# Reordered first phase, and the softmax sums of the second inverted on GpSimd

### Which function is being tuned?

```python
xn = layernorm(x)                                # x: 4 x 1024 x 128, f32
q, k, v = split(xn @ W_qkv + b_qkv)              # 16 heads of width 8
bias = slopes[:, None, None] * minimum(idx[None, :] - idx[:, None], 0)
w = softmax(q @ k.T / sqrt(8) + bias)            # 1024 x 1024 for each head and batch
attn = (w @ v) @ W_proj + b_proj
scores = softmax(xn @ gate_w.T + gate_b)         # 8 experts, the top 2 taken
for e in range(8):                               # gate_e = count(top_i == e) * sum(top_v)
    inter = xn @ wi.T + bi + (xn @ lora_A[e].T) @ lora_B[e].T
    ffn += gate_e[..., None] * (relu(inter) @ wo.T + bo)
out = x + attn + ffn
```

### What was edited?

In the first phase VectorE's row sums, means and inverse root of group 3 and the norm of chunk `c + 3` move to later places in its order; ScalarE's squares of that group are spread in another way over chunk 1; the two banks of chunk 1's queries and keys are exchanged; and TensorE executes four matmuls on constants at its start. In the second phase GpSimd computes the inverses of the softmax sums, for all groups but the last, as a power of -1 followed by one Newton step (four operations on 128 x 48 elements), and the reciprocal on VectorE goes. The last group is still inverted on VectorE.

```diff
@@ -155,7 +155,8 @@
             ratio = tmp("ratio", [P, TILES])
             root = tmp("root", [P, TILES])
             shifted = tmp("shifted_bits", [P, TILES], I32)
-            warm = tmp("warm", [P, 2])
+            warm = tmp("warm", [P, P])
+            warmed = tmp("warmed", [P, 1])
 
             GROUPS = (slice(0, CT), slice(CT, NT), slice(NT, 2 * NT), slice(2 * NT, TILES))
             s_x = [sem(f"x_loaded{k}") for k in range(len(GROUPS))]
@@ -295,7 +296,7 @@
                 load_x(3)
 
             def start_vector(dve):
-                nc.vector.memset(warm[:, 0:1], 1.0).then_inc(s_warm, 1)
+                nc.vector.memset(warm[:, :], 1.0).then_inc(s_warm, 1)
                 row_sums(dve, 0)
                 means(dve, 0)
                 row_sums(dve, 1)
@@ -306,7 +307,7 @@
             def start_scalar(act):
 
                 act.wait_ge(s_warm, 1)
-                nc.scalar.activation(warm[:, 1:2], warm[:, 0:1], ACT.Sqrt)
+                nc.scalar.activation(warmed[:, :], warm[:, 0:1], ACT.Sqrt)
                 square(act, 0)
                 root_of(act, 0)
                 square(act, 1)
@@ -315,9 +316,17 @@
             def load_exp(act):
 
                 act.wait_ge(s_root, 3)
-                nc.scalar.activation(warm[:, 1:2], warm[:, 0:1], ACT.Exp)
+                nc.scalar.activation(warmed[:, :], warm[:, 0:1], ACT.Exp)
+
+            def run_up(pe):
+
+                pe.wait_ge(s_warm, 1)
+                for _ in range(4):
+                    nc.tensor.matmul(psum[:, 7, :].rearrange("p (n w) -> p n w", n=CT), warm[:, :],
+                                     warm[:, :].unsqueeze(1).to_broadcast([P, CT, P]), start=True, stop=True)
 
             norms = Steps()
+            norms.run_up = run_up
             norms.load_exp = load_exp
             norms.load, norms.start_vector, norms.start_scalar = load, start_vector, start_scalar
             norms.blank_values = blank_values
@@ -620,8 +629,8 @@
     MASK_BANKS = (3, 4)
     SWAPPED, SHIFTED = 12, 14
     LAST_SPLIT = {(CHUNKS - 2, 6 + 3 * n): (n // 3, n % 3) for n in range(6)}
-    LATE_SQUARES = {(0, 2, 0): range(2 * NT, 2 * NT + 2), (1, 0, 0): range(2 * NT + 12, 2 * NT + 14),
-                    (1, 0, 1): range(2 * NT + 14, TILES)}
+    LATE_SQUARES = {(1, 0): range(2 * NT, 2 * NT + 2), (1, 1): range(2 * NT + 2, 2 * NT + 3),
+                    (1, 2): range(2 * NT + 3, 2 * NT + 5), (1, 4): range(2 * NT + 5, TILES)}
     PICK, SUMS = 14, 4
 
     def early(c):
@@ -638,7 +647,7 @@
 
     def qk_bank(c, j):
 
-        return FIRST_QK_BANKS[j] if c == 0 else QK_BANKS[j]
+        return FIRST_QK_BANKS[j] if c == 0 else QK_BANKS[1 - j] if c == 1 else QK_BANKS[j]
 
     def x_bank(c):
 
@@ -714,11 +723,11 @@
         def queries_keys(c, par):
 
             pe.wait_ge(xt_copied, c + 1)
-            if c == 1:
-                pe.wait_ge(qk_copied, 1)
-            elif c >= 2:
+            if c >= 2:
                 pe.wait_ge(vx_copied, (c - 1) * CT + (CT if c == 2 else 3))
             for j, w in enumerate((wq, wk)):
+                if c == 1 and j == 1:
+                    pe.wait_ge(qk_copied, 1)
                 nc.tensor.matmul(psum[:, qk_bank(c, j), :], w[:, :], xnT[:, par], start=True,
                                  stop=True).then_inc(qk_ready, 1)
 
@@ -729,7 +738,7 @@
                 pe.wait_ge(mt_copied, 2 * c)
             for n in range(CT):
                 if c == 1 and n == 3:
-                    pe.wait_ge(qk_copied, 3)
+                    pe.wait_ge(qk_copied, 4)
                 elif c == 1:
                     pe.wait_ge(vx_copied, n + 1)
                 elif c >= 2 and n == 2:
@@ -810,6 +819,7 @@
                 last = output_tile(c, n)
             last.then_inc(y_ready, 1)
 
+        norms.run_up(pe)
         norms.wait_front(pe)
         turn_x(0, 0)
         values_loras(0, 0)
@@ -912,8 +922,8 @@
                     wait(act, hid_ready, c * NF + f + k - 1)
                     nc.scalar.activation(relu[:, k, 0], psum[:, 6 + k, :], ACT.Relu,
                                          bias=bcol[:, BI + f + k:BI + f + k + 1]).then_inc(in1_used, 1)
-                    if (c, f, k) in LATE_SQUARES:
-                        norms.square(act, 3, LATE_SQUARES[c, f, k])
+                    if k == 0 and (c, f) in LATE_SQUARES:
+                        norms.square(act, 3, LATE_SQUARES[c, f])
                 if c == CHUNKS - 1 and f == 2:
                     steps.copy_maxima(act, 0, 0, MAXIMA_BANK)
                 for k in range(2):
@@ -922,6 +932,8 @@
                                          bias=bcol[:, BI + f + k:BI + f + k + 1]).then_inc(in2_used, 1)
                 if f == 0 and c + 1 < CHUNKS:
                     gate(c + 1)
+                    if (c, 1) in LATE_SQUARES:
+                        norms.square(act, 3, LATE_SQUARES[c, 1])
                 elif f == 0:
                     gate_bias(c, par)
             if c + 2 < CHUNKS:
@@ -937,8 +949,8 @@
                 norms.make_constants(act)
             if c + 1 < CHUNKS:
                 gate_bias(c, par)
-            if c == 0:
-                norms.square(act, 3, range(2 * NT + 2, 2 * NT + 12))
+            if (c, NF) in LATE_SQUARES:
+                norms.square(act, 3, LATE_SQUARES[c, NF])
 
         norms.start_scalar(act)
         copy_x(0, 0)
@@ -1064,8 +1076,6 @@
         norm(2, 0)
         choose(1, 1)
         gate_sum(0, 0)
-        norms.row_sums(dve, 3)
-        norms.means(dve, 3)
         split_qk(0, 0)
 
         halves = iter(FIRST_HALVES)
@@ -1077,20 +1087,21 @@
                     steps.reduce_half(dve, *half)
                     if (c, n) in LAST_SPLIT:
                         split_step(CHUNKS - 1, (CHUNKS - 1) % 2, *LAST_SPLIT[c, n])
-            if c + 3 < CHUNKS and c != 1:
-                norm(c + 3, 1 - par)
             if c + 1 < CHUNKS:
                 gate_sum(c + 1, 1 - par)
-            if c == 1:
-                norms.rsqrt(dve, 3)
-                norm(c + 3, 1 - par)
             if c + 2 < CHUNKS:
                 copy_products(c + 2, par)
                 choose(c + 2, par)
+            if c == 0:
+                norms.row_sums(dve, 3)
+                norms.means(dve, 3)
+                split_qk(1, 1)
             if c + 1 < CHUNKS:
                 add_output(dve, c, par)
-            if c == 0:
-                split_qk(1, 1)
+            if c == 1:
+                norms.rsqrt(dve, 3)
+            if c + 3 < CHUNKS:
+                norm(c + 3, 1 - par)
             if c + 3 < CHUNKS:
                 split_qk(c + 2, par)
         for c in range(CHUNKS):
@@ -1152,6 +1163,11 @@
     y_cols = tmp("y_cols", [P, CHUNK])
     y_turned = tmp("y_turned", [P, 4, CT, RING * YW])
     y_inv = tmp("y_inv", [P, 4 * CT, RING])
+    y_guess = tmp("y_guess", [P, 4 * CT, RING])
+    y_miss = tmp("y_miss", [P, 2, 4 * CT, RING])
+    minus_one = tmp("minus_one", [P, 4 * CT, RING])
+    two = tmp("two", [P, 4 * CT, RING])
+    constants_set = sem("inverse_constants")
     turned = tmp("turned", [P, 2, CHUNK])
     s_ready, d_ready = steps.s_ready, steps.d_ready
     e_ready = sem("exponentials")
@@ -1162,6 +1178,7 @@
     y_copied = sem("y_copied")
     yt_ready = sem("y_t_in_psum")
     y_inverse = sem("y_inverse")
+    y_guessed = sem("y_inverse_chain")
     turn_ready = sem("heads_t_in_psum")
     turn_copied = sem("heads_t_copied")
     last_copied = sem("last_heads_t_copied")
@@ -1265,6 +1282,18 @@
         sp.wait_ge(stored, 16 * CHUNKS)
 
     def pool_program(pool):
+        def invert_on_pool(g):
+
+            sums = y_turned[:, :, :, :].rearrange("p g q (u w) -> p (g q) u w", w=YW)[:, :, :, D]
+            pool.wait_ge(yt_copied, g + 1)
+            nc.gpsimd.tensor_tensor(y_guess[:, :, :], sums, minus_one[:, :, :], ALU.pow).then_inc(y_guessed, 1)
+            pool.wait_ge(y_guessed, g * 3 + 1)
+            nc.gpsimd.tensor_tensor(y_miss[:, 0], y_guess[:, :, :], sums, ALU.mult).then_inc(y_guessed, 1)
+            pool.wait_ge(y_guessed, g * 3 + 2)
+            nc.gpsimd.tensor_tensor(y_miss[:, 1], two[:, :, :], y_miss[:, 0], ALU.subtract).then_inc(y_guessed, 1)
+            pool.wait_ge(y_guessed, g * 3 + 3)
+            nc.gpsimd.tensor_tensor(y_inv[:, :, :], y_guess[:, :, :], y_miss[:, 1], ALU.mult).then_inc(y_inverse, 1)
+
         def body(t, v):
             u, slot = number(t, v), slot_of(v)
             for i in range(NT):
@@ -1280,7 +1309,11 @@
                 if i == NT // 2 and not beyond(t, v + 1):
                     steps.part_maxima(pool, t, v + 1)
                 if i == 5 and begins(v) and v:
+                    invert_on_pool(earlier(t, v))
                     norm_y(pool, nc.gpsimd.tensor_tensor, earlier(t, v))
+        nc.gpsimd.memset(minus_one[:, :, :], -1.0).then_inc(constants_set, 1)
+        nc.gpsimd.memset(two[:, :, :], 2.0).then_inc(constants_set, 1)
+        pool.wait_ge(constants_set, 2)
         units(body, pool)
 
     def pe_program(pe):
@@ -1500,8 +1533,6 @@
```

(2 more changed lines are left out.)

### What did one profiled run look like?

How to read it: one execution, slowest core, us unless ns; L and a number is a source line. 1 busy time by engine, 2 the same in 40 slices (tenths; PEclk the granted TensorE clock), 3 DMA queues, 4 the chain that set the end, 5 groups by cost and what they waited for, 6 DMA issues and landing times.

```text
span 839.1 us, 24647 instructions
## 1 busy us (share of the span) xinstructions
PE 810.2 (97%) x8492; PEld 361.4 (43%) x8492; DVE 768.1 (92%) x1473; ACT 616.0 (73%) x808; POOL 321.4 (38%) x542
## 2 busy tenths in 40 slices
PE   5888999999999999999999999999999999999998
PEld 3445565444444434434344434344444343444445
DVE  6988785898999999999999999999999999999933
ACT  6663555336788788788888787887888788787884
POOL 1443555343333334333333334334333333343341
PEclk9999999999999999999999999999999999999999
DMA  6238433020111111111111111111111111112002
GB/s 178 66 98 198 112 92 83 2 75 2 42 42 42 43 44 46 56 52 43 45 40 40 40 40 40 40 40 40 40 40 41 41 40 48 53 46 54 3 27 77
DMA packets 42037, 46.02 MB, mean 55 GB/s; under 512 B 7516, under 2 KB 30812, under 8 KB 41992
## 3 DMA queue, kind: packets, MB, share of 16 engines
q1 hardware_dynamic: 41992, 45.43, 19.8%
HBM read 30.33 MB, written 14.68 MB: 54 GB/s over the span
## 4 chain that ended last, share of the span: by engine, by line
PE 91%; DVE 4%; issue 1%; ACT 1%; DMA 1%; SPq 1%; POOL 0%; DVEq 0%; POOLq 0%; ACTq 0%
PE psum L1346 34%; PE psum L450 21%; PE psum L1314 17%; PE psum L800 3%; PE psum L779 3%; PE psum L771 2%; PE psum L765 2%; PE psum L739 1%; PE psum L722 1%; PE psum L1382 1%; DVE res L980 1%; PE psum L1357 1%; SPq L1118 1%; PE psum L528 1%; PE psum L749 1%
## 5 line engine op out<-in xcount | busy, mean ns | idle before, releaser
L487 DVE TENSOR_REDUCE negmax<-psum 128x1 f32<-128x512 f32 x976 | 589.9, 683 | 7.4 <-PE psum L450 7.3
L1456 ACT ACTIVATE probs<-psum 128x1024 f32<-128x1024 f32 x512 | 497.2, 1022 | 120.6 <-PE psum L1314 120.3
L1277 POOL TENSOR_TENSOR probs<-probs,factor 128x256 f32<-128x256 f32 x256 | 187.1, 731 | 382.6 <-ACT probs L1456 382.5
L1346 PE MATMUL psum<-probs,v_stage 128*32 128x256 f32 x4096 | 324.3, 391 | 1.0 <-issue 0.6
L450 PE MATMUL psum<-k_stage,q_stage 63*128 63x128 bf16 (+7 forms) x1792 | 245.2, 289 | 1.6 <-DVE negmax L472 0.6
L1314 PE MATMUL psum<-q_stage,k_stage 63*128 63x128 bf16 (+7 forms) x1792 | 217.2, 287 | 2.4 <-issue 1.4
L450 PEld LDWEIGHTS psum<-k_stage,q_stage 63*128 63x128 bf16 (+1 forms) x1792 | 110.9, 94 | 154.3 <-issue 94.7
L1346 PEld LDWEIGHTS psum<-probs,v_stage 128*32 128x32 f32 x4096 | 82.0, 108 | 117.0 <-issue 109.9
L1314 PEld LDWEIGHTS psum<-q_stage,k_stage 63*128 63x128 bf16 (+1 forms) x1792 | 80.9, 94 | 113.4 <-ACT probs L1456 88.2
L681 POOL TENSOR_TENSOR hid<-relu 128x512 f32<-128x512 f32 x32 | 42.5, 1343 | 72.3 <-ACT relu L921 71.9
L913 ACT ACTIVATE relu<-psum,bcol 128x512 f32<-128x512 f32 x32 | 22.0, 687 | 58.9 <-PE psum L771 58.9
(11 more groups left out here) (99 smaller groups left out, 460.0 us busy)
## 6 DMA issues: line engine op xcount, KB each, us to landing
k_stage<-k_parts SPq DMA_DIRECT2D x64, 192.0 KB
q_parts<-parts SPq DMA_DIRECT2D x48, 128.0 KB, 2.4
k_parts<-parts SPq DMA_DIRECT2D x48, 128.0 KB, 2.4
q_stage<-q_parts SPq DMA_DIRECT2D x64, 96.0 KB
factor<-in_factors SPq DMA_DIRECT2D x32, 128.0 KB, 2.5
k_stage<-in_k_rows SPq DMA_DIRECT2D x64, 48.0 KB
out<-acc SPq DMA_DIRECT2D x8, 256.0 KB, 2.3
q_stage<-in_const_rows SPq DMA_DIRECT2D x64, 6.0 KB
```

The costliest lines, as they stand in the source:

```text
L487: nc.vector.tensor_reduce(negmax[:, slot_of(v), j, a, h:h + 1], psum[:, bank, :], AX_X, ALU.max, negate=True).then_inc(half_used, 1)
L1277: nc.gpsimd.tensor_tensor(tile, tile, factor[:, slot], ALU.mult).then_inc(d_ready, 1)
L1346: ins = nc.tensor.matmul(y_ps[g:g + VP, cols], v_stage[:, slot, i, a, :], probs[:, (2 * i + c) % PROBS, a, cols], start=(i == 0 and begins ...
L1456: nc.scalar.activation(probs[:, n % PROBS], psum[:, bank:bank + 2, :], ACT.Exp).then_inc(e_ready, 1)
```

### What were the times without the change?

| what | value |
|---|---|
| median of 3 runs | 840.66 us (838.75 to 842.42) |
| profiled execution | 840.92 us, span 839.1 us |
| TensorE busy | 810.2 us (97%) |
| VectorE busy | 768.1 us (92%) |
| ScalarE busy | 616.0 us (73%) |
| GpSimd busy | 321.4 us (38%) |
| second phase begins | about 190 us |

### What happened to the run time?

The edit cost 10.1% of the run time.

The changed kernel takes 926.48 us (923.68 to 927.73), the one before 839.84 us beside it: ratio 1.1009, 95% interval 1.0992 to 1.1026. The forecast was 828 us, so it missed by 98 us and on the wrong side.

What follows compares the result with a forecast made beforehand. The prediction held VectorE to pace the second phase, although TensorE showed 198.88 us busy. From 840.7 us it took 11 us for the first phase and 2 us for the inverses: 827.7, rounded to 828 us, range 822.5 to 834.5 us.

Steps and rivals of the forecast that it cites:

- a product is used two steps after GpSimd writes it, which covers a few microseconds: Second phase: slack of GpSimd's diagonal products before use, taken to hide the power's unknown price; nothing counted for it.
- other side: Second phase: ten power calls each delay weighting 1.5 us (15 us), front gains only 5; near 851 us; slower given 0.03.
- what VectorE's reciprocals are worth: Second phase: ten of eleven VectorE inverses of 0.443 us go; at most 4.4 us, 2 counted.
- the front: First phase: reordered VectorE and ScalarE work, recovered clock and matmuls at the start together save 11 us.
- 8.5 of the 10.1 us of waits: First phase, 20 to 80 us: TensorE's waits for VectorE's copies (5.3 us) and ScalarE's rectified tiles (4.8 us); 8.5 us go.
- The early matmuls: Kernel start: extra matmuls lift the first eight value matmuls from 3.89 to 1.94 us; 1 us counted, squares hiding part.
- The slow output matmuls of the second chunk: First phase, 40 to 80 us: clock of 0.91 follows waits; 32 output matmuls, 5.36 against 3.73 us, give 1.5 us back.

### Why was the prediction wrong?

**The main cause.** The power that GpSimd computes on 128 x 48 elements takes 8.06 us, and stands in GpSimd's order ahead of the diagonal products that TensorE needs for the weighting. Each of ten calls stops TensorE for about 7.5 us (75.1 us in all), and behind the stop TensorE works at a granted clock of 0.50 until it is back at 1.00, some 5.5 us later. With a product in the power's place, which leaves the inverses out, the kernel took 835.04 us instead of 926.48 us; with the full power, cut in six pieces between the diagonal products, it took 835.99 us. So some 90 us (926.5 - 836.0) is the price of one long instruction ahead of urgent ones in an engine's order, and not of the power's total work.

**The step that failed: "a product is used two steps after GpSimd writes it, which covers a few microseconds".** With this the forecast put nothing on the power in its sum. The way of reasoning was right, both sizes were not. The slack was taken as a few microseconds without reading it. TensorE stops at 269.95 us, 1.7 us behind the time at which the diagonal product would have started, and that product needs 0.73 us itself, which leaves about 0.9 us. And the power, set beside operations of 0.22 us, costs 161 ns for each element of a partition. No row of before shows its price, and that alone should have forbidden a chance of 0.03 for a slower kernel: the stall is only 0.55 us shorter than the power (8.06 - 7.51), and was again with a power on half of the elements and a product on the rest in its place (4.42 - 3.86), so by an estimate from both any price over some 0.6 us in this place reaches TensorE, ten times; a product of 0.31 us there stopped it nowhere. The forecast's own other side had the mechanism (ten calls that hold up the weighting), but with 1.5 us a call where some 9.1 us was measured (68.3 us for three units against 59.2 us with the product). The Trainium skill's "GPSIMD Engine Reference", 3.1 Elementwise, gives 4,497 ns for an addition of two operands of 2,048 elements, 2.2 ns an element; an estimate from that page would be 0.1 us for 48 elements and a dispatch. The product here (0.31 us) is of that size, the power is not, and the measurement decides: a power is not such an operation.

**The term left out: the clock behind a stall.** Against the kernel with a product, the span grew by 93.9 us (924.5 - 830.6). Waits for GpSimd are 75.1 us of it, and 19.1 us are longer busy time of TensorE (828.4 - 809.3) for the same matmuls, near 1.9 us a stall. With the power on half of the elements the ten waits fell to 38.6 us, but the longer busy time stayed, 21.5 us: a stall of 3.9 us costs as much in clock as one of 7.5 us. That the slower clock makes that busy time is read from the stretches at 0.50; no run held the clock up through a stall to separate it.

**Right in size: what VectorE's reciprocals are worth.** The forecast counted 2 us, at most 4.4 us, because it held VectorE to pace the second phase. Three units take 59.4 us in the kernel before and 59.5 us with only the new first phase; without the reciprocal they take 59.2 us with a product in the power's place and 59.1 us with the power in six pieces ((813.1 - 280.9) / 9). That is 2 to 4 us over ten groups. Time saved when VectorE does less fits the reason given, but TensorE was busy almost without a gap as well, and no run changed its load.

**Less than half of it came: the front.** The forecast gave 11 us for the changes of the first phase. They gain 4.7 us in the trace, and about 3.5 us in the timed runs with the inverses back on VectorE (838.59 us against 841.71 us). One trace is a rough measure of it: in the five profiled kernels with this first phase the first matmul of the scores starts between 186.6 and 190.3 us, against 193.4 us in the one trace of before. TensorE's waits from 10 to 190 us in the changed kernel show what became of "8.5 of the 10.1 us of waits" (who for whom: total us, times, longest):

```profile
PE psum L748 <- DVE xa L984: 3.9, 2, 2.0
PE psum L720 <- DVE xn L240: 3.6, 1, 3.6
...
PE psum L788 <- ACT relu L923: 0.5, 2, 0.3
```

The waits for ScalarE nearly went, as forecast, from 4.8 to 0.5 us (0.5 to 2.3 us in the five traces). Those for VectorE's copies only went from 5.3 to 3.9 us (2.8 to 5.0), and a new one of 3.6 us came (1.2 to 4.0): chunk 3's norm had been moved too, behind the splits and the output addition, and ended late. This move was not in the sum. VectorE's order of time in the changed kernel, and GpSimd's beside it:

```profile
52.85 4.85 DVE L240 TENSOR_SCALAR xn<-acc,negmean,rstd 128x128 f32<-128x128 f32 x4
...
90.92 1.11 DVE L240 TENSOR_SCALAR xn<-acc,negmean,rstd 128x128 f32<-128x128 f32 x4
```
```profile
52.77 1.05 POOL L679 TENSOR_TENSOR masked<-xa,swap 128x512 f32<-128x512 f32 x1
53.91 2.48 POOL L690 TENSOR_TENSOR hid<-relu 128x512 f32<-128x512 f32 x2
56.35 1.26 POOL L663 TENSOR_TENSOR acc<-acc,brow 128x512 f32<-128x512 f32 x1
```

The four instructions of this norm take 4.85 us where GpSimd works without a pause, and those of a later chunk 1.11 us, where GpSimd is idle; in the kernel before chunk 3's took 2.06 us. In its new place that norm met more of GpSimd's work. With the same first phase and the inverses back on VectorE, GpSimd paused for 0.40 us at this point, the norm took 2.77 us, and TensorE waited 1.2 us for it instead of 3.6 us:

```profile
52.98 2.77 DVE L240 TENSOR_SCALAR xn<-acc,negmean,rstd 128x128 f32<-128x128 f32 x4
```

The Trainium skill ("SBUF — State Buffer", Who interferes with whom) has VectorE and GpSimd share one pair of ports, which one instruction holds to its end, with VectorE's `tensor_scalar` among those that may want it. The trace agrees in the stretch (4.85 us with no pause of GpSimd, 2.77 us with one); no run took GpSimd's work away to show it. How the missing gain divides between that norm and the rest was not tried.

The early matmuls were to lift the first eight value matmuls from 3.89 to 1.94 us, and 1 us was counted for it. They went to 3.62 us only: the early ones ended 1.36 us before the first real matmul, and the granted clock is 0.50 from 10 to 12 us. The 1 us came, but most of it by another way, and that was luck: the turning matmuls (L711, now L720) on either side of them went from 1.08 and 1.00 us to 0.63 and 0.60 us, and the first matmul of the queries starts at 14.04 us where it started at 15.02 us. TensorE's order of time, first before and then in the changed kernel:

```profile
8.74 1.08 PE L711 MATMUL psum<-ident,xn 128*128 128x128 f32 x4 [8.74 <-DVE xn L239]
10.51 3.89 PE L739 MATMUL psum<-wx,xnT 128*128 128x264 f32 x8 [0.69 <-ACT xnT L872]
...
15.02 1.02 PE L722 MATMUL psum<-xnT,wq 128*128 128x512 f32 x2
```
```profile
1.07 6.40 PE L325 MATMUL psum<-warm 128*128 128x512 f32 x8 [1.07 <-DVE warm L299]
8.83 0.63 PE L720 MATMUL psum<-ident,xn 128*128 128x128 f32 x4 [1.36 <-DVE xn L240]
10.14 3.62 PE L748 MATMUL psum<-wx,xnT 128*128 128x264 f32 x8 [0.69 <-ACT xnT L882]
...
14.04 1.02 PE L731 MATMUL psum<-xnT,wq 128*128 128x512 f32 x2
```

The slow output matmuls of the second chunk, 5.36 us, did come back to 3.73 us, the 1.5 us of the forecast; in the kernel with a product in the power's place, which has the same first phase, they took 5.37 us again, so this gain does not come every time.

### What carries over to other kernels?

Before an operation is moved to an engine that "has room", read two numbers: its duration on that engine, by a single look if no row has it, and the slack of the next thing in that engine's order that another engine waits for. The busy share (38% here) says neither. If the operation is long but its work fits, cut it into pieces about as long as the gaps (here 1.3 and 1.8 us, in gaps of 1.5 to 1.8 us) and put them between the critical instructions: the same power cost some 90 us in one piece and nothing that could be measured in six (835.99 us against 835.04 us with a product in its place).

### What did the runs show of the hardware?

- A power on GpSimd takes 161 ns for each f32 element of a partition and about 0.3 us fixed: 1.32 us for 6 elements, 1.80 us for 9, 4.18 us for 24, 8.06 us for 48. A product on the same 48 takes 0.31 us, and VectorE's reciprocal 0.44 us.
- A stall of 3.9 us of TensorE and one of 7.5 us are both followed by a granted clock of 0.50, and both cost about 2 us on top of the wait.
- VectorE's maxima, read from PSUM, take 681 ns (median) beside the power on GpSimd and without it; its norms, read from SBUF, take 1.11 us for four where GpSimd is idle and 4.85 us beside GpSimd's sums and masks.
- Four matmuls on constants (6.40 us) at the start did not keep the clock up: after 1.36 us of idle, 0.63 us of matmuls and 0.69 us of idle the granted clock is 0.50 from 10 to 12 us.
